# Loads in halves on two queues, mask folded into spare score rows, and new engine orders, in a one-core vision-transformer kernel

**Profiler page.** The page is one execution under the profiler, slowest core; times in us unless marked ns, Lnnn a source line. Parts: engine busy times, 40 slices in busy tenths (PEclk is TensorE's granted clock), DMA queues, the critical chain, the costliest instruction groups (busy, mean ns, idle before and its releaser), DMA issues.

```text
span 57.1 us, 1019 instructions
## 1 busy us (share of the span) xinstructions
PE 47.3 (83%) x308; PEld 38.1 (67%) x308; DVE 35.0 (61%) x149; ACT 30.1 (53%) x78; POOL 22.5 (39%) x36
## 2 busy tenths in 40 slices
PE   2999909899659999999999999999776878589700
PEld 1768708699449999997999998864323447267500
DVE  1000082420005399799945796999999999999720
ACT  5300002212499502346566659938949989899200
POOL 4700000340001996994840040053765959950000
PEclk9999999999999999999999999999999999999999
DMA  0689989999999100000000000000000000000262
GB/s 0 174 224 279 230 241 283 272 225 224 379 375 332 64 0 0 11 0 0 0 6 0 0 0 0 0 11 0 0 0 6 0 0 0 0 0 0 67 187 71
DMA packets 3714, 5.23 MB, mean 92 GB/s; under 512 B 1099, under 2 KB 2877, under 8 KB 3613
## 3 DMA queue, kind: packets, MB, share of 16 engines
q1 hardware_dynamic: 3709, 5.17, 32.2%
HBM read 4.71 MB, written 0.45 MB: 90 GB/s over the span
## 4 chain that ended last, share of the span: by engine, by line
PE 38%; DMA 17%; DVE 17%; SPq 9%; POOL 5%; issue 5%; ACT 1%; DVEq 1%
DMA patch_sb<-patches_dram 17%; PE psum L739 11%; PE psum L783 6%; PE psum L806 5%; DVE y_sb L605 4%; PE psum L859 4%; PE psum L793 3%; POOL yg_sb L337 2%; SPq L273 2%; POOL rinv L329 2%; DVE alpha L543 2%; SPq L272 2%; PE psum L772 2%; PE psum L824 2%; DVE st L522 2%
## 5 line engine op out<-in xcount | busy, mean ns | idle before, releaser
L739 PE MATMUL psum<-wtok_sb,patch_sb 128*128 128x192 f32 (+1 forms) x60 | 13.0, 357 | 2.6 <-DMA wtok_sb<-w_tok_dram 1.4
L739 PEld LDWEIGHTS psum<-wtok_sb,patch_sb 128*128 128x128 f32 (+1 forms) x60 | 10.4, 200 | 3.9 <-DMA patch_sb<-patches_dram 3.0
L885 PE MATMUL psum<-warm_sb 128*128 128x256 bf16 x39 | 6.9, 337 | 1.0 <-DVE warm_sb L700 1.0
L370 ACT ACTIVATE h_sb<-psum 128x192 f32<-128x192 f32 (+1 forms) x5 | 1.6, 324 | 10.3 <-PE psum L754 10.3
L315 POOL TENSOR_TENSOR rstd<-ve,expo 128x1 f32<-128x1 f32 (+1 forms) x5 | 3.6, 728 | 8.4 <-DVE ve L490 8.3
L329 POOL TENSOR_TENSOR rinv<-ve,expo 128x1 f32<-128x1 f32 (+1 forms) x5 | 3.2, 651 | 9.4 <-DVE ve L533 9.4
L885 PEld LDWEIGHTS psum<-warm_sb 128*128 128x128 bf16 x39 | 4.6, 119 | 2.6 <-DVE warm_sb L700 1.0
L337 POOL TENSOR_TENSOR yg_sb<-y_sb,gout_sb 128x512 f32<-128x512 f32 x4 | 5.1, 1276 | 2.2 <-DVE y_sb L605 2.2
L480 DVE BATCH_NORM_STATS2 st<-h_sb 128x6 f32<-128x192 f32 (+1 forms) x5 | 1.7, 348 | 6.7 <-ACT h_sb L370 6.7
L783 PE MATMUL psum<-xT_sb,a_sb 96*96 96x128 f32 (+1 forms) x40 | 4.8, 268 | 0.0
L783 PEld LDWEIGHTS psum<-xT_sb,a_sb 96*96 96x96 f32 x40 | 4.5, 163 | 0.1
(11 more groups left out here) (99 smaller groups left out, 108.8 us busy)
## 6 DMA issues: line engine op xcount, KB each, us to landing
patch_sb<-patches_dram SPq DMA_DIRECT2D x3, 384.0 KB, 9.9
win_f<-w_in_dram SPq DMA_DIRECT2D x1, 768.0 KB, 9.8
wtok_sb<-w_tok_dram SPq DMA_DIRECT2D x3, 192.0 KB, 3.6
patch_sb<-patches_dram SPq DMA_DIRECT2D x3, 128.0 KB, 2.7
wout_f<-w_out_dram SPq DMA_DIRECT2D x1, 384.0 KB, 10.1
out_dram<-out_sb SPq DMA_DIRECT2D x2, 192.0 KB, 2.3
wqk_sb<-w_qk_dram SPq DMA_DIRECT2D x1, 288.0 KB, 5.6
gout_sb<-g_out_dram SPq DMA_DIRECT2D x1, 256.0 KB, 8.0
```

Of the source, the lines that this page charges most:

```text
L739: nc.tensor.matmul(in_embed[t][0:n, 0:D], patch_sb[:, t, k, 0:n], wtok_sb[:, k, :], start=(k == 0), stop=False)
L885: nc.tensor.matmul(in_warm[:, 0:2 * P], warm_sb[:, 0:P], warm_sb[:], start=True, stop=True)
```

**Old kernel.**

| | before |
|---|---|
| time, median of 3 runs | 59.24 us (58.95 to 59.86) |
| span of the profiled execution | 57.1 us |
| busy: PE, DVE, ACT, POOL | 47.3, 35.0, 30.1, 22.5 us |
| read from HBM | 4.71 MB |
| transfer rate from 5 to 10 us | 259 GB/s, DMA engines 97% busy |
| PE waits for loads of the embedding | 1.4 us (weights), 1.1 us (patches) |
| DVE busy, 40 to 50 us | 9.93 of 10 us |

**Task.**

```python
h = patches @ W.T + b                      # 768 -> 192
h = concatenate([cls_tok, h])              # 37 tokens per image
xn = layernorm(h)
Q, K, V = split(xn @ W_proj.T)
h = h + xn + softmax(Q @ K.T + causal_mask) @ V      # one head, per image
x = layernorm(h)
def bitlinear(x, w, g):                    # weights to -1, 0, 1; inputs to 8 bits
    return quantized(rmsnorm(x, g)) @ ternary(w).T
up, gate = split(bitlinear(x, w_in, g_in))           # 192 -> 2 x 512
h = h + bitlinear(silu(gate) * up, w_out, g_out)     # 512 -> 192
```

**Patch.**

- The embedding of tile 0 is cut in two parts, not three. The Q and K weights, the patches of tiles 1 to 4 and the FFN input weights are each loaded in two halves, one on SyncE's queue, one on ScalarE's. The patches of all tiles come ahead of the FFN weights. Of the table of token rows only the six rows that are used are loaded, over a tile that VectorE zeroes.
- The mask table and its product are gone. The score product contracts over 96 rows in each of two parts; rows 96 to 127 were unused. GpSimd now fills these 32 rows of both operands at the start with numbers whose products are 0 for a visible pair and hugely negative for a hidden one.
- Small VectorE operations on one column use tensor_scalar with a column as scalar in place of tensor_tensor and scalar_tensor_tensor.
- The quantization of tile 4's FFN products (yr) moves from VectorE to ScalarE. The early dummy silu (tab) is dropped.
- The output is stored tile by tile, three on SyncE's queue and two on ScalarE's.
- PSUM banks are assigned anew, and every engine's order is new.

The diff, cut; the old orders stand in the kernel above.

```diff
             for p in range(EMBED_PARTS):
                 part = slice(PART_CH * p, PART_CH * (p + 1))
+                sp.dma_start(wtok_sb[:, part], w_tok[:, part]).then_inc(s_wtok[p], 16)
                 sp.dma_start(patch_sb[:, 0, part], patches[:, 0, part]).then_inc(s_patch0[p], 16)
-                sp.dma_start(wtok_sb[:, part], w_tok[:, part]).then_inc(s_wtok[p], 16)
-                if p == EMBED_PARTS - 2:
-                    sp.dma_start(token_sb[:], token_rows).then_inc(s_token, 16)
...
-            for t in range(3, TILES):
-                sp.dma_start(patch_sb[:, t, :, 0:SIZE[t]], patches[:, t, :, 0:SIZE[t]]).then_inc(s_patch[t], 16)
...
+            sp.dma_start(wqk_sb[:, 0:2], w_qk[:, 0:2]).then_inc(s_wqk, 16)
+            sp.dma_start(patch_sb[:, 1, 0:PART_CH], patches[:, 1, 0:PART_CH]).then_inc(s_patch[1], 16)
+            sp.dma_start(patch_sb[:, 2, 0:PART_CH], patches[:, 2, 0:PART_CH]).then_inc(s_patch[2], 16)
+            sp.dma_start(patch_sb[:, 3, 0:PART_CH], patches[:, 3, 0:PART_CH]).then_inc(s_patch[3], 16)
+            sp.dma_start(patch_sb[:, 4, 0:PART_CH, 0:SIZE[4]], patches[:, 4, 0:PART_CH, 0:SIZE[4]]).then_inc(s_patch[4], 16)
+            sp.dma_start(win_f[:, 1], w_in[:, 1]).then_inc(s_win, 16)
             sp.dma_start(gout_sb[:], g_out.partition_broadcast(P)).then_inc(s_gout, 16)
...
-            for t in range(0, TILES - 1, 2):
-                sp.wait_ge(out_ready, t + 2)
-                sp.dma_start(out[P * t:P * (t + 2), :].rearrange("(t p) d -> p t d", p=P),
-                             out_sb[:, t:t + 2, :]).then_inc(s_stored, 16)
...
+            def store(t):
+                sp.wait_ge(out_ready, t + 1)
+                sp.dma_start(out[P * t:P * t + SIZE[t], :], out_sb[0:SIZE[t], t, :]).then_inc(s_stored, 16)
...
+            store(0); store(1); store(3)
+            sp.wait_ge(s_stored, 16 * TILES)
...
+            def by_image(rows):
+                return rows.rearrange("p (i c) -> p i c", c=CTX)
...
+            def by_eight(rows):
+                return rows.rearrange("p (g i c) -> p g i c", i=IMAGE_IDS, c=CTX)
...
+            hidden, query = xT_sb[HALF:P], gT_sb[HALF:P]
+            pool.wait_ge(prob_zeroed, 1)
+            nc.gpsimd.memset(hidden, 0.0).then_inc(hidden_zeroed, 1)
+            nc.gpsimd.memset(query, 0.0).then_inc(query_zeroed, 1)
+            pool.wait_ge(hidden_zeroed, 1)
+            nc.gpsimd.affine_select(out=by_image(hidden[:, 0]), in_=by_image(hidden[:, 0]), compare_op=ALU.is_ge, fill=-HIDE,
+                                    base=0, pattern=[[0, IMAGES], [-1, CTX]], channel_multiplier=1).then_inc(hidden_ready, 1)
+            nc.gpsimd.affine_select(out=by_eight(hidden[:, 1]), in_=by_eight(hidden[:, 1]), compare_op=ALU.is_equal, fill=-HIDE,
+                                    base=4, pattern=[[0, IMAGES // IMAGE_IDS], [1, IMAGE_IDS], [0, CTX]],
+                                    channel_multiplier=-1).then_inc(hidden_image, 1)
+            pool.wait_ge(hidden_image, 1)
+            pool.wait_ge(hidden_ready, 1)
+            nc.gpsimd.memset(xT_sb[HALF:HALF + 4, 1], 0.0).then_inc(hidden_cleared, 1)
+            pool.wait_ge(hidden_cleared, 1)
+            late = by_image(xT_sb[HALF:HALF + 4, 1])
+            nc.gpsimd.affine_select(out=late, in_=late, compare_op=ALU.is_ge, fill=-HIDE, base=32,
+                                    pattern=[[0, IMAGES], [-1, CTX]], channel_multiplier=1).then_inc(hidden_ready, 1)
+            pool.wait_ge(query_zeroed, 1)
+            pool.wait_ge(hidden_ready, 2)
+            nc.gpsimd.affine_select(out=by_image(query[:, 0]), in_=by_image(query[:, 0]), compare_op=ALU.not_equal, fill=1.0,
+                                    base=0, pattern=[[0, IMAGES], [-1, CTX]], channel_multiplier=1).then_inc(query_ready, 1)
+            nc.gpsimd.affine_select(out=by_eight(query[:, 1]), in_=by_eight(query[:, 1]), compare_op=ALU.not_equal, fill=1.0,
+                                    base=4, pattern=[[0, IMAGES // IMAGE_IDS], [1, IMAGE_IDS], [0, CTX]],
+                                    channel_multiplier=-1).then_inc(query_image, 1)
+            pool.wait_ge(query_image, 1)
+            pool.wait_ge(query_ready, 1)
+            late = by_image(gT_sb[HALF:HALF + 4, 1])
+            nc.gpsimd.affine_select(out=late, in_=late, compare_op=ALU.not_equal, fill=1.0, base=32,
+                                    pattern=[[0, IMAGES], [-1, CTX]], channel_multiplier=1).then_inc(query_ready, 1)
+            pool.wait_ge(query_ready, 2)
...
+            pow1(0); hx(0); pow1(1); hx(1); pow1(2); hx(2); pow1(3); hx(3); wround(0); pow1(4); pow2(0); hx(4)
+            pow2(1); wround(1); pow2(2); pow2(3); yg(0); pow3(0); pow2(4); yg(1); yg(2); pow3(1); yg(3); pow3(2)
+            pow3(3); pow3(4)
...
+            act.wait_ge(token_zeroed, 1)
+            for r in range(0, KIND_ROWS, 32):
+                nc.scalar.dma_start(token_sb[r:r + 2], token_rows[r:r + 2]).then_inc(s_token, 16)
+            nc.scalar.dma_start(wqk_sb[:, 2:4], w_qk[:, 2:4]).then_inc(s_wqk, 16)
+            nc.scalar.dma_start(patch_sb[:, 1, PART_CH:KCH], patches[:, 1, PART_CH:KCH]).then_inc(s_patch[1], 16)
+            nc.scalar.dma_start(wv_sb[:], w_v).then_inc(s_wv, 16)
+            nc.scalar.dma_start(patch_sb[:, 2, PART_CH:KCH], patches[:, 2, PART_CH:KCH]).then_inc(s_patch[2], 16)
+            nc.scalar.dma_start(patch_sb[:, 3, PART_CH:KCH], patches[:, 3, PART_CH:KCH]).then_inc(s_patch[3], 16)
+            nc.scalar.dma_start(patch_sb[:, 4, PART_CH:KCH, 0:SIZE[4]], patches[:, 4, PART_CH:KCH, 0:SIZE[4]]).then_inc(s_patch[4], 16)
+            nc.scalar.dma_start(win_f[:, 0], w_in[:, 0]).then_inc(s_win, 16)
+            nc.scalar.dma_start(wout_f[:], w_out).then_inc(s_wout, 16)
+            nc.scalar.dma_start(gin_sb[:], g_in.partition_broadcast(P)).then_inc(s_gin, 16)
...
+            def store(t):
+                act.wait_ge(out_ready, t + 1)
+                nc.scalar.dma_start(out[P * t:P * t + SIZE[t], :], out_sb[0:SIZE[t], t, :]).then_inc(s_stored, 16)
...
+            hc(0); hc(1); acopy(0); hc(2); xTc(0); gTc(0); xTc(1); hc(3); wabs_(0); prb(0); gTc(1); pTc(0)
+            vc(0); hc(4); wabs_(1); xTc(2); xTc(3); prb(1); vc(1); gTc(2); pTc(1); xTc(4); gTc(3); prb(2)
+            gTc(4); prb(3); xr(0); pTc(2); vc(2); pTc(3); prb(4); vc(3); xr(1); q1c(0); silu(0); vc(4); pTc(4)
+            q1c(1); xr(2); sq(0); q1c(2); xr(3); silu(1); silu(2); q1c(3); sq(1); xr(4); silu(3); q1c(4); sq(2)
+            sq(3); silu(4); yr(0); yr(1); sq(4); q2c(0); yr(2); yr(3); q2c(1); yr(4); q2c(2); q2c(3); q2c(4)
+            store(2); store(4)
...
-                nc.vector.scalar_tensor_tensor(alpha1[0:n, t:t + 1], smax1[0:n, t:t + 1], QMAX, wdeq[0:n, 0:1],
-                                               ALU.max, ALU.mult).then_inc(alpha_ready, 1)
+                nc.vector.tensor_scalar(alpha1[0:n, t:t + 1], smax1[0:n, t:t + 1], QMAX, wdeq[0:n, 0:1],
+                                        ALU.max, ALU.mult).then_inc(alpha_ready, 1)
...
+            nc.vector.memset(token_sb[:], 0.0).then_inc(token_zeroed, 1)
...
+            rowp(0); st1f(0); ag1(0); ve1f(0); st1f(1); xn(0); ag1(1); ve1f(1); xn(1); st1f(2); ag1(2); ve1f(2)
+            xn(2); st1f(3); ag1(3); ve1f(3); nmx(0); xn(3); rin(0); wsc(0); wiv(0); h2(0); st1f(4); ag1(4)
+            nmx(1); ve1f(4); st2f(0); wdq(0); wclip(0); ag2(0); rin(1); wsc(1); xn(4); xg(0); ve2f(0); wqn(0)
+            wiv(1); nmx(2); xmx(0); h2(1); sp1(0); st2f(1); alpha(0); ag2(1); nmx(3); ka(0); rx(0); ve2f(1)
+            k1f(0); xg(1); c2(0); xmx(1); sp1(1); nmx(4); alpha(1); rin(2); ka(1); wdq(1); rx(1); rin(3); k1f(1)
+            c2(1); wclip(1); rin(4); h2(2); st2f(2); ag2(2); h2(3); xg(2); st2f(3); ve2f(2); xmx(2); ag2(3)
+            rx(2); ve2f(3); xg(3); k1f(2); y(0); xmx(3); sp1(2); rx(3); h2(4); k1f(3); alpha(2); st2f(4); ka(2)
+            sp1(3); ag2(4); alpha(3); ms(0); ve2f(4); xg(4); y(1); xmx(4); ka(3); rx(4); c2(2); sp1(4); k1f(4)
+            y(2); ymx(0); y(3); alpha(4); ry(0); ms(1); ymx(1); k2f(0); ymx(2); ry(1); ka(4); ms(2); k2f(1)
+            y(4); c2(3); ymx(3); ry(2); ms(3); k2f(2); ry(3); c2(4); ygd(4); k2f(3); ms(4); ymx(4); sp2(0)
+            ry(4); sp2(1); k2f(4); sp2(2); al2f(0); wqn(1); al2f(1); sp2(3); sp2(4); al2f(2); al2f(3); al2f(4)
+            fin(0); fin(1); fin(2); fin(3); fin(4)
...
             def S(t):
                 n = SIZE[t]
                 if t == 0:
-                    pe.wait_ge(s_mask, 16)
-                    pe.wait_ge(identb_ready, 1)
-                nc.tensor.matmul(in_score[t][0:n, 0:WIN[t]], identb[0:n, 0:n], mask_sb[0:n, WIN_AT[t]:WIN_AT[t + 1]],
-                                 start=True, stop=False)
+                    pe.wait_ge(hidden_ready, 2)
+                    pe.wait_ge(query_ready, 2)
                 pe.wait_ge(gT_ready, t + 1)
                 for c in range(2):
-                    mm = nc.tensor.matmul(in_score[t][0:n, 0:WIN[t]], gT_sb[:, t, c, 0:n],
```

(104 more changed lines are left out.)

114 lines of the change are left out of this document (4 added, 110 removed).

**Outcome.** The edit saved 5.4% of the run time.

The changed kernel takes 56.18 us in the median of 4 runs (55.51 to 56.91); before, 59.09 us in the same batch (58.48 to 59.86). The ratio is 0.946, 95% interval 0.936 to 0.955: faster by about 5%.

A forecast was written before the change was run, and what follows sets the result against it. Loads bound the kernel to 16.3 us, TensorE to 35.1 us, then VectorE. 23.6 us of TensorE work from 8.5 us plus gaps ends attention at 32.6 us, a gain of 2.5 us: 56.6 us, range 54.6 to 58.8.

The forecast's parts named there:

- The front: Loads and TensorE: tile 2's patches near 11 us, then 23.6 us of gapless work from 8.5 us; gain 2.5 us.
- The end of attention: On TensorE: attention, ending at 35.1 us before, would end at 32.6 us with gaps, a gain of 2.5 us.
- Stores and small operations give little: Output stores and small operations late in the kernel: claimed to give little, with no size stated.
- VectorE's later work shifts the end rather than shortening the tail: VectorE's nearly full stage after attention: work hardly smaller, so the end only shifts; no separate gain stated.
- GpSimd's fills: GpSimd's start: memsets and selects of 8.5 to 11 us, done at 11 to 13.5 us, when layer norm 0 needs GpSimd.
- The dropped early silu: Table load in VectorE's full stage; together with selects twice as long, 61 us; slower by over 2% given 0.09.

**Why the time fell, and what the prediction had right and wrong.**

The main cause is the front. Before, TensorE reached tile 2's embedding ahead of its patches, which were queued behind the FFN weights and the mask and landed at 16.3 us. After, the patches come first, in halves on two queues, the engine lists follow that order, and the embedding starts at 12.2 us without a wait. With the loads alone put back in the new kernel, TensorE waited 2.39 us for those patches, the first y and the first output came 2.65 us later, and the time rose from 56.18 to 58.74 us by the medians (55.51 to 57.61 by the lowest times). The new forms of the small operations are worth another 1.3 to 1.7 us, and the rest of the change takes about as much away again.

**The front, right.** The prediction put tile 2's patches near 11 us; the halves landed by 10.7 us (issued at 3.9 us at the latest, at most 6.8 us to landing). It put the end of tile 0's embedding at 8.5 us; it was 8.9. It reckoned 23.6 us of TensorE work without a gap, up to what in the kernel before is the end of the third tile's value product (35.1 us); in the new kernel TensorE came there at 31.7 us, after 22.7 us without a wait, counted from the end of tile 0's embedding, 0.9 less than reckoned. Its gain of 2.5 us lies at what undoing the loads costs, 2.1 to 2.6 us.

**The end of attention, missed.** It took 35.1 us for the end of TensorE's gapless stretch and of nearly all attention before, and put the new end at 32.6 us. But 35.1 us is only where the chain of waits leaves TensorE: before, TensorE was busy for 4.97 of the 5 us from 35 to 40 us, and its last value product ended at 38.1 us. In the new kernel that product ran at 36.1 to 36.9 us, a gain of 1.2 us and not 2.5: it waited 1.6 us for copies that ScalarE made only after a table load and the first silu. What came earlier was the FFN of tile 0, its first product of silu and up by 4.7 us.

**"Stores and small operations give little", wrong.** With the 35 small operations alone put back to their old forms the kernel took 57.51 us, 1.3 us more by the medians and 1.7 by the lowest times. The prediction gave them no price; by busy time the new form is even the longer one (0.20 against 0.15 us). What it missed stood in the trace of before, in VectorE's full stage, here beside GpSimd's product:

```profile
41.02 0.15 DVE L557 RECIPROCAL eps<-alpha_sq 128x1 f32<-128x1 f32 x1
41.09 1.18 DVE L543 SCALAR_TENSOR_TENSOR alpha<-smax,wdeq 128x1 f32<-128x1 f32 x1
...
45.46 1.00 DVE L649 SCALAR_TENSOR_TENSOR k<-ymax_inv,rinv 128x1 f32<-128x1 f32 x1
```

```profile
40.98 1.27 POOL L337 TENSOR_TENSOR yg_sb<-y_sb,gout_sb 128x512 f32<-128x512 f32 x1 [0.34 <-DVE y_sb L605]
...
45.17 1.27 POOL L337 TENSOR_TENSOR yg_sb<-y_sb,gout_sb 128x512 f32<-128x512 f32 x1
```

Two operations on a single column took 1.18 and 1.00 us, and each ended within 0.02 us of GpSimd's product. In the new kernel an operation of the new form that started while such products ran (42.01 us; two products, one right behind the other, from 39.84 to 42.33) took 0.20 us. On the stores the runs show nothing against it: from the last output to the end of the span it is 2.6 us before and after.

**"VectorE's later work shifts the end rather than shortening the tail", right only in sum.** The first y came 4.7 us earlier, the last one 3.1, the first output 3.4. The 1.6 us between the first two are no loss by themselves, since VectorE's new list has 2.1 us of work behind the first y that stood ahead of it before. The loss shows in the times: with loads and small operations both put back, the kernel took 60.55 us, 1.7 us more than the kernel before in that batch, so the rest of the change costs time beside the old loads. The forecast of 56.6 us came close by luck in this part: two things that it left out, a gain of 1.3 to 1.7 us from the small operations and a loss of 1.6 to 1.7 us from the rest, cancel.

**GpSimd's fills, rightly a risk, with a cost elsewhere.** They took 8.4 us and ended at 10.9 us, just below the forecast of 8.5 to 11 us and of 11 to 13.5 us. GpSimd's part of layer norm 0 came 0.8 us late by them, but VectorE's list has the step that needs it behind tile 1's statistics (12.74 us), and TensorE had embeddings to do until 14.25 us. What the prediction didn't see is VectorE beside them: its six operations that split the rows of the class token and bias into parts for TensorE took 1.8 us before, with GpSimd idle, and 3.2 us in the new kernel, beside the selects. TensorE didn't wait for them in the new kernel's profiled execution. It did for 1.1 us in those with the early silu put back (3.7 us for the six) and with loads and small operations both put back (4.4 us). No run leaves the fills out, so that they are the cause is argued from the times side by side.

**The dropped early silu.** The table load did land on the chain of waits, for 1.28 us, as the prediction feared. With the early silu put back into ScalarE's idle time, the first silu came 1.0 us sooner relative to its input, and from the end of tile 0's embedding to the last y the profiled execution was 1.0 us shorter. The time fell by 0.4 us by the medians and 0.6 by the lowest, with overlapping ranges. So the dropped early silu may be the larger part of the loss of 1.6 to 1.7 us; that is argued from one trace and not shown by the times. The mask in the spare rows, the stores and the new lists were not undone singly.

**What to carry to other kernels.**

Order the loads by when the busiest engine wants each, and change the engine lists with them: the same order of loads in the old lists cost 5.15 us, since one list still waited for a weight that now came late and the products behind that wait ran at half the clock. Look for operations whose duration is many times that of their like, and compare their ends with those of other engines: an operation on one column that takes 1.2 us is a wait in disguise, and another form of it may not wait. When a forecast comes out right, undo the parts all the same: here two unforeseen ones cancelled. And before a distance between two steps is read as the length of a stage, look whether the same work lies between them in both kernels.

**What the runs showed of the hardware.**

VectorE's one-column operations with two inputs in SBUF stood still while GpSimd's product ran: up to 1.39 us in place of 0.14, by how much of the product was left, in the kernel before and in both kernels with the old forms. A product with one input in PSUM did not wait (0.67 us at 40.22 us in the new kernel, inside GpSimd's product), nor did tensor_scalar on a column (0.20 us). The Trainium skill, page "SBUF — State Buffer", section "Who interferes with whom", states that a VectorE instruction with two SBUF inputs contends with a GpSimd instruction that reads SBUF, that the ports they share are an exclusive lock, and that the order of issue decides who blocks. The traces agree on the contention: the long one-column operations, in the kernel before and with the small operations alone put back, ended within 0.02 us of a GpSimd product. On the order they are not clear, as one of them began at 40.47 us, ahead of its product (40.59 us), and still ended with it.

Copies and casts of VectorE on the token rows took longer beside GpSimd's fills. The last of them, before and then with the early silu put back, and the select that ran beside the latter:

```profile
8.76 0.25 DVE L713 CAST row_part<-row_rest 2x192 bf16<-2x192 f32 x1
```

```profile
9.01 0.81 DVE L734 CAST row_part<-row_rest 2x192 bf16<-2x192 f32 x1
```

```profile
8.88 0.83 POOL L314 TENSOR_SCALAR_AFFINE_SELECT gT_sb<-gT_sb 32x592 f32<-32x592 f32 x1
```

The copy ahead of it took 0.20 us before, with GpSimd idle, and 0.72 to 0.88 us in the kernels with the fills. The three transfers of these rows, 11 KB in all and first in ScalarE's queue at 1.4 us, were waited for until 5.2 us by VectorE in the new kernel, until 5.5 us with loads and small operations both put back and until 6.1 us with the early silu put back. In the last two TensorE then waited 1.1 us for the split rows, and tile 0's embedding ended near 10.0 instead of 8.9 us: in the first of them mostly by the slower operations, in the second by both.

In the profiled executions with the loads alone or the small operations alone put back, the granted clock of TensorE averaged 0.66 between 45 and 50 us, part of it at the lower level (1.2 GHz); in the new kernel it stayed at 2.4 GHz throughout. From 35 to 45 us TensorE was busy for 7.04 and 6.07 us in those two and for 7.12 us in the new kernel, and with both parts put back together the clock stayed at the full level, so these rows don't say what decides it. With the FFN weights put ahead of the patches it averaged 0.84 and 0.81 from 40 to 45 and from 45 to 50 us. The dip doesn't explain the price of the small operations: in both kernels with the old forms, one with it and one without, the last y comes 10.34 us after the first and the first output 4.7 us after the last y. Part of the time lost with the loads alone put back may be this dip: the first output came 2.65 us later than in the new kernel, and the end of the span 3.2 us.
